# Attention: four of an item's 48 low shares computed on VectorE, and the division by the sum on ScalarE in steps of 32 columns

## The chip, the cores and the metric

The kernel runs on one core of a Trainium2 chip, as one launch. The metric is the device time of that launch in microseconds, the median of several runs. One execution was also taken by the hardware profiler; all rows below come from it. Engines in the rows: PE is TensorE (PEld its weight loads), DVE is VectorE, ACT is ScalarE, POOL is GpSimd, SP is SyncE, whose queue issues the DMAs.

## The reference

A layer of a transformer: x + layernorm(attention(layernorm(x))), then the same around a feed-forward part with experts. Only the attention matters here; four sequences of 1024 tokens, 16 heads of 32 columns.

```python
q = _rope((x @ w_q.T).reshape(Bc, Tc, H, D).transpose(0, 2, 1, 3))
k = _rope((x @ w_k.T).reshape(Bc, Tc, H, D).transpose(0, 2, 1, 3))
v = (x @ w_v.T).reshape(Bc, Tc, H, D).transpose(0, 2, 1, 3)
scores = jnp.einsum('bhqd,bhkd->bhqk', q, k) * SCALE
scores = jnp.where(tok_mask[None, None], scores, -jnp.inf)
attn = jax.nn.softmax(scores, axis=-1)
ctx = jnp.einsum('bhqk,bhkd->bhqd', attn, v)
```

The block mask comes out as causal by blocks of 64 tokens (`tok_mask`), since the dilation is one block.

## The kernel before

The stages run one after the other, with a barrier between them: projection (layer norm, q, k, v, rotation), attention, the mix with the output product and the routing, the loading of the experts' weights, the experts.

The attention stage (`attention_phase`) has 16 items: one sequence and four heads each. An item has 48 chunks, and 48 is also the number of its first-pass tiles. Queries are taken in two groups of 512 columns: group 0 has 4 chunks of keys per head (chunks 0 to 15), group 1 has 8 per head (chunks 16 to 47). A chunk is 128 keys by the 512 queries of its group, or, on the diagonal, by the last 384, 256 or 128 of them; so an item has 24 chunks of 512 columns and 8 of each narrower width. In group 1 the narrow ones are the last three of a head's eight.

Two passes are needed. The **first pass** (L715) multiplies q and k so that VectorE can take each query's largest score (L646, `reduce`); that is done for item i+1 while item i is in its second pass. The maxima of a group are written as a shift (L654, L659, L661, `write_shift`), turned by TensorE (L722), copied by ScalarE (L619, `take_shift`) and sent by DMA into the rows of q, so that the **second pass** (L732) yields scores that are already shifted. ScalarE takes their exp (L630). The product with v is to be more exact than one bfloat16 product: the upper half of each f32 probability is read in place as bfloat16 (`high_half`), and the rest, the **low share**, is probability minus upper half, written as float16 by GpSimd (L605). TensorE multiplies both with v (`with_v`, L746 and L748); v itself is held in three parts side by side, with a column of ones in front, so that a head's result has the sum of its probabilities in its first column.

At a head's end (128 in all, number m) VectorE adds the three parts out of PSUM (L667, `add_parts`), inverts the sums (L672, `invert`) and multiplies (L680, `divide`) into `ctx_sb`, which SP stores group by group.

Each engine's order is written out by hand:

- TensorE, in step n (n runs over all chunks of all items): second pass n, first pass of the same place in the next item, at two steps of an item the turn of a shift, then the product with v of chunk n - 8 (LAG is 8). Second pass n waits for exp n - 2, as there are two PSUM slots for it (SB is 2); a first pass waits until VectorE has reduced the one four places earlier (FB is 4); the product with v waits for the low share of its own chunk.
- ScalarE: exp n for n in order; behind the exps of chunks 3 and 19 of an item a shift copy.
- VectorE, in step n: the reduction of first pass n; then, where a head's last chunk was n - 9, `add_parts`; where it was n - 10, `invert`; where it was n - 11, `divide`. The shift is written behind the reductions of chunks 15 and 47.
- GpSimd: the low shares in order, each waiting for its exp. Sixteen slots hold probabilities and low shares.

The line that sets VectorE's three steps apart:

```python
finish_at = {last_chunk(m) + LAG + 1: m for m in range(8 * ITEMS)}
...
for back, step in enumerate((add_parts, invert, divide)):
    if n - back in finish_at:
        step(finish_at[n - back])
```

Of the kernel before, what the change touches and what calls it, by code (L numbers as in the profile page):

```python
# [11 lines left out]
ALU = mybir.AluOpType  # L12
ACT = mybir.ActivationFunctionType
AX_X = mybir.AxisListType.X

P = 128
# [68 lines left out]
    nc.gpsimd.tensor_tensor(shift, neg_mean, rstd, ALU.mult).then_inc(shift_ready, 1)  # L85


def make_identity(nc, eng, identity, made):

    nc.gpsimd.memset(identity[:], 0.0).then_inc(made, 1)  # L90
    eng.wait_ge(made, 1)
    nc.gpsimd.affine_select(out=identity[:], in_=identity[:], compare_op=ALU.not_equal, fill=1.0,
                            base=0, pattern=[[-1, P]], channel_multiplier=1).then_inc(made, 1)


def project_phase(nc, consts, x, w_qkv, cos_cols, sin_cols, qk_cols, v_rows):
# [13 lines left out]
    with Space(nc, "a_") as s:  # L110
        identity, norm_consts = consts.identity, consts.norm_consts
        w_raw = s.sb("w_raw", [P, NW, CT, CHUNK])
        w = s.sb("w", [P, 2, NW, CT, CHUNK], F32R)
# [4 lines left out]
        mean_var = s.sb("mean_var", [P, XB, 2])  # L118
        coef = s.sb("coef", [P, XB, 4])
# [17 lines left out]
        eps_added, rstd_ready, shift_ready = s.sem("eps_added"), s.sem("rstd_ready"), s.sem("shift_ready")  # L137
# [69 lines left out]
        @block.gpsimd  # L207
        def _(pool):
            make_identity(nc, pool, identity, id_made)
            make_norm_constants(nc, pool, norm_consts, norm_consts_made)  # L210
            nc.gpsimd.memset(v_sb[:, :, :, 0:1], 1.0).then_inc(norm_consts_made, 1)

            def coefficients(m):
                layer_norm_coefficients(nc, pool, norm_consts, mean_var[:, m % XB], coef[:, m % XB],
                                        stats_ready, eps_added, rstd_ready, shift_ready, m + 1)

            def rotate(q):
                u = q % 2
                pool.wait_ge(qk_read, 2 * q + 2)
                if q >= 2:  # L220
                    pool.wait_ge(qk_lo_ready, 2 * (q - 2) + 2)
                nc.gpsimd.tensor_tensor(rot[:, u, 0], turned[:, u, 0], turned[:, u, 1], ALU.subtract).then_inc(rotated, 1)
                nc.gpsimd.tensor_tensor(rot[:, u, 1], turned[:, u, 2], turned[:, u, 3], ALU.add).then_inc(rotated, 1)

            def third_part(m):
                u = m % 2
                pool.wait_ge(v1_ready, m + 1)
                nc.gpsimd.tensor_tensor(v_sb[:, u, :, 1 + 2 * D:1 + 3 * D], v_rest[:, u].rearrange("p (h d) -> p h d", d=D),
                                        v_sb[:, u, :, 1 + D:1 + 2 * D], ALU.subtract).then_inc(v2_ready, 1)

            for m in range(5):
                coefficients(m)
            for g in range(NG):
                for p in range(PAIRS):
                    q = PAIRS * g + p
                    if q + 5 < NT:
                        coefficients(q + 5)
                    rotate(q)
                for i in range(1, GT + 1):
                    third_part(GT * g + i - 1)  # L240

        @block.scalar
        def _(act):
            def normalise(m):
                act.wait_ge(shift_ready, m + 1)
# [191 lines left out]
def attention_phase(nc, consts, qk_cols, v_rows, aux_q, aux_k, ctx_rows):  # L437
# [4 lines left out]
    HI, D = 4, 32  # L442
    HG = C // (HI * D)
    ITEMS = B * HG
# [19 lines left out]
    FG0 = HI * GT  # L464
    assert NC == len(first) == 48 and NG == 2
    LAG, RP, SB, FB = 8, 16, 2, 4
    SHIFT1_AT, SHIFT0_AT = 3, FG0 + 3

    def last_chunk(m):
        i, g, h = m // 8, m // 4 % 2, m % 4  # L470
# [24 lines left out]
    with Space(nc, "b_") as s:  # L495
# [13 lines left out]
        parts = s.sb("parts", [P, 2, GT, D])  # L509
        recip = s.sb("recip", [P, 2, GT])  # L510
# [14 lines left out]
        lo_ready = s.sem("lo_ready")  # L525
# [5 lines left out]
        def high_half(r):  # L531
            return prob[:, r].bitcast(BF16)[:, 1::2]
# [67 lines left out]
        @block.gpsimd  # L600
        def _(pool):
            for n in range(NC * ITEMS):
                r, w = n % RP, G - P * second[n % NC][3]
                pool.wait_ge(exp_ready, n + 1)
                nc.gpsimd.tensor_tensor(p_lo[:, r, :w], prob[:, r, :w], high_half(r)[:, :w], ALU.subtract).then_inc(lo_ready, 1)  # L605

        @block.scalar
        def _(act):
            act.wait_ge(id_made, 2)
            nc.scalar.activation(identity_r[:], identity[:], ACT.Copy).then_inc(id_r_made, 1)  # L610
            act.wait_ge(aux_loaded, 32)
            n_aux = aux_q.shape[0]
            nc.scalar.activation(aux_r[0:n_aux], aux_raw[0:n_aux], ACT.Copy).then_inc(aux_ready, 1)

            def take_shift(i, g):
                act.wait_ge(shift_in_psum, NG * i + g + 1)
                if i >= 1:
                    act.wait_ge(shift_spread[g], 16 * HI * i)
                nc.scalar.activation(stage[:, g], ps_first[0:2 * HI, slot(SHIFT, NG * i + g)], ACT.Copy).then_inc(stage_ready, 1)  # L619

            take_shift(0, 0)
            take_shift(0, 1)
            for i in range(ITEMS):
# [12 lines left out]
        @block.vector
        def _(dve):
# [10 lines left out]
            def write_shift(i, g):  # L648
# [7 lines left out]
                if i >= 1:  # L656
# [4 lines left out]
                nc.vector.tensor_tensor(shiftc[:, tiles, 1:2 * HI:2], src, shiftc[:, tiles, 0:2 * HI:2].bitcast(F32),  # L661
                                        ALU.subtract).then_inc(shift_written, 1)

            def add_parts(m):
                acc = ps_ctx[:, m % 2, 0:GT * VW].rearrange("p (t w) -> p t w", w=VW)
                dve.wait_ge(pv_done, last_chunk(m) + 1)
                nc.vector.tensor_reduce(parts[:, m % 2], acc[:, :, 1:VW].rearrange("p t (a d) -> p t d a", d=D), AX_X,  # L667
                                        ALU.add).then_inc(parts_ready, 1)

            def invert(m):  # L670
                acc = ps_ctx[:, m % 2, 0:GT * VW].rearrange("p (t w) -> p t w", w=VW)
                nc.vector.reciprocal(recip[:, m % 2], acc[:, :, 0]).then_inc(recip_ready, 1)  # L672

            def divide(m):
                i, g, h = m // 8, m // 4 % 2, m % 4
                dve.wait_ge(parts_ready, m + 1)
                dve.wait_ge(recip_ready, m + 1)
                if h == 0 and i >= 2:
                    dve.wait_ge(ctx_stored[NG * (i % 2) + g], 16 * (i // 2))
                nc.vector.tensor_tensor(ctx_sb[:, i % 2, GT * g:GT * (g + 1), h * D:(h + 1) * D], parts[:, m % 2],  # L680
                                        recip[:, m % 2].unsqueeze(2).broadcast_to([P, GT, D]), ALU.mult).then_inc(ctx_ready, 1)

            for c in range(NC):
                reduce(0, c)
# [4 lines left out]
            for n in range(NC * ITEMS + LAG + 4):  # L689
                i, c = n // NC, n % NC  # L690
                if i < ITEMS - 1:
                    reduce(i + 1, c)
                for back, step in enumerate((add_parts, invert, divide)):
                    if n - back in finish_at:
                        step(finish_at[n - back])
                if i < ITEMS - 1 and c == FG0 - 1:
                    write_shift(i + 1, 0)
                if i < ITEMS - 1 and c == NC - 1:
                    write_shift(i + 1, 1)

        @block.tensor
        def _(pe):
# [32 lines left out]
            def with_v(n):  # L735
# [4 lines left out]
                    pe.wait_ge(v_loaded[u], 16 * (i // 2 + 1))  # L740
                if kt == 0 and m >= 2:
                    pe.wait_ge(recip_ready, m - 1)
                pe.wait_ge(lo_ready, n + 1)
                for t in range(t0, GT):
                    cols = slice((t - t0) * P, (t - t0 + 1) * P)
                    nc.tensor.matmul(ps_ctx[:, m % 2, t * VW:(t + 1) * VW], high_half(r)[:, cols], v3[:, u, kt, h],  # L746
# [892 lines left out]
```

## Time and profile before

| | |
|---|---|
| median of 3 runs | 2477.5 us (2474.17 to 2478.7) |
| the profiled execution | 2475.11 us, its span 2473.3 us |
| attention stage, first to last low share | about 463 to 1072 us of the span |
| GpSimd's low shares, 768 of them | 609.5 us busy |

The profile's page gives, for each group of equal instructions, the time in which at least one of them ran and the mean duration of one, and then the idle time of the engine just before them with what ended it. A window row gives its limits, its length, and then, for each engine, the busy time and the count of instructions. A timeline gives start and duration; where several instructions are merged into one row (x2), the duration is that of all. Durations overlap where an engine starts an instruction before its predecessor has ended.

### The profile page before, as it was taken

To read this page: it belongs to the slowest core of one execution; us is meant where nothing else is said; L and a number is where in the kernel's file an instruction comes from. 1 tells how busy PE (TensorE), PEld (TensorE's weight loads), DVE (VectorE), ACT (ScalarE), POOL (GpSimd) and SP (SyncE) were. 2 spreads that over 40 slices of the span, in tenths; PEclk is the share of its full clock that TensorE was granted. 3 is DMA by queue.
4 is the path that set the end of the run, shared out by engine and by line. 5 is a ranking of instruction groups with operands and counts; after the bars stand their busy time and mean duration, and the time that the engine had idled before them with its cause. 6 is when DMAs were issued, how large, how long until landed. Compare 5 with 4: busy or idle time off the path is not lost. (4 is left out here: it accounts for less than half of the span.)

```text
span 2473.3 us, 44178 instructions
## 1 busy us (share of the span) xinstructions
PE 2135.2 (86%) x14976; PEld 1746.0 (71%) x14976; DVE 1825.8 (74%) x4020; ACT 890.1 (36%) x1735; POOL 926.7 (37%) x1419
## 2 busy tenths in 40 slices
PE   6889860999999999958777199999999999999997
PEld 5767650666666666647666188888888888888885
DVE  6565630898988988736666388888888888888886
ACT  4333320366666666633333322222222222222221
POOL 3444430599999999943221000010111100011001
PEclk9999985799999999979898599999999999999999
DMA  6454442434444444126665801111111111111100
GB/s 198 162 165 154 141 138 81 111 106 133 122 114 130 111 128 117 45 85 195 185 193 166 246 6 52 52 52 51 51 51 51 51 51 47 51 51 51 47 18 30
DMA packets 198366, 246.81 MB, mean 100 GB/s; under 512 B 18758, under 2 KB 136518, under 8 KB 197548
## 3 DMA queue, kind: packets, MB, share of 16 engines
q1 hardware_dynamic: 198188, 244.67, 33.5%
q8 instruction: 83, 1.36, 0.2%
q14 instruction: 95, 0.78, 0.1%
HBM read 146.20 MB, written 96.63 MB: 98 GB/s over the span
## 5 line engine op out<-in xcount | busy, mean ns | idle before, releaser
L605 POOL TENSOR_TENSOR b_p_lo<-b_prob 128x512 f16<-128x512 f32 (+3 forms) x768 | 609.5, 831 | 101.8 <-ACT b_prob L630 101.8
L1384 ACT ACTIVATE e_h<-e_ps_h,e_b_sb 128x256 f32<-128x256 f32 x512 | 219.7, 471 | 736.8 <-PE e_ps_h L1488 730.7
L1478 PEld LDWEIGHTS e_ps_h<-e_xT,f_w 128*128 128x128 f32 x3072 | 399.2, 188 | 77.6 <-issue 54.0
L1478 PE MATMUL e_ps_h<-e_xT,f_w 128*128 128x256 f32 x3072 | 405.3, 280 | 54.2 <-DMA e_z_lo<-zm_cols 53.7
L630 ACT ACTIVATE b_prob<-b_ps_second 128x512 f32<-128x512 f32 (+3 forms) x768 | 376.3, 490 | 205.9 <-PE b_ps_second L732 188.7
L80 POOL TENSOR_TENSOR e_coef<-e_mean_var,k_norm_consts 128x1 f32<-128x1 f32 x32 | 9.5, 298 | 999.2 <-DVE e_mean_var L1450 999.2
L1507 PE MATMUL e_ps_y<-f_w,e_h_hi 128*128 128x512 f32 x1024 | 362.3, 394 | 0.0
L715 PE MATMUL b_ps_first<-b_kT,b_qT 112*128 112x512 f32 (+3 forms) x768 | 272.7, 365 | 81.1 <-DMA b_kT<-qk_cols 80.7
L732 PE MATMUL b_ps_second<-b_qT,b_kT 115*128 115x512 f32 (+3 forms) x768 | 325.4, 424 | 1.1 <-DMA b_qT<-b_stage 0.9
L746 PEld LDWEIGHTS b_ps_ctx<-b_v,b_prob 128*128 128x128 bf16 x2304 | 183.1, 98 | 196.6 <-POOL b_p_lo L605 119.8
L646 DVE TENSOR_REDUCE b_pmax<-b_ps_first 128x1 f32<-128x512 f32 (+3 forms) x512 | 284.1, 580 | 45.8 <-PE b_ps_first L715 43.7
L746 PE MATMUL b_ps_ctx<-b_v,b_prob 128*128 128x97 bf16 x2304 | 282.2, 212 | 25.4 <-POOL b_p_lo L605 13.3
L748 PE MATMUL b_ps_ctx<-b_v,b_p_lo 128*128 128x65 bf16 x2304 | 263.8, 193 | 0.0
L1507 PEld LDWEIGHTS e_ps_y<-f_w,e_h_hi 128*128 128x128 f32 x1024 | 192.4, 188 | 46.2
L715 PEld LDWEIGHTS b_ps_first<-b_kT,b_qT 112*128 112x128 f32 x768 | 152.2, 201 | 88.8 <-issue 78.3
L1422 DVE TENSOR_TENSOR e_h_lo<-e_h,e_h_hi 128x512 fp32r<-128x512 f32 x256 | 183.8, 718 | 26.7
L1507 PE MATMUL e_ps_y<-f_w,e_h_lo 128*128 128x512 f32 x512 | 203.0, 396 | 0.0
L748 PEld LDWEIGHTS b_ps_ctx<-b_v,b_p_lo 128*128 128x128 f16 x2304 | 191.9, 99 | 0.0
L404 PE MATMUL a_ps_qk<-a_xnT,a_w 128*128 128x512 f32 x768 | 183.2, 395 | 1.7 <-DVE a_xnT L325 1.7
L646 DVE TENSOR_REDUCE b_negmax<-b_ps_first 128x1 f32<-128x128 f32 (+3 forms) x256 | 118.2, 479 | 82.5 <-PE b_ps_first L715 78.4
L404 PEld LDWEIGHTS a_ps_qk<-a_xnT,a_w 128*128 128x128 f32 x768 | 143.8, 190 | 31.6 <-DVE a_xnT L325 2.1
L1416 DVE TENSOR_TENSOR e_h<-e_h,e_wk 128x256 f32<-128x256 f32 x256 | 108.0, 422 | 75.3 <-ACT e_h L1384 75.3
(146 smaller groups left out, 3638.1 us busy)
## 6 DMA issues: line engine op xcount, KB each, us to landing
qk_cols<-a_qk_sb SPq DMA_DIRECT2D x128, 256.0 KB
b_qT<-qk_cols SPq DMA_DIRECT2D x192, 128.0 KB, 2.9
b_kT<-qk_cols SPq DMA_DIRECT2D x192, 128.0 KB, 3.2
xnT_cols<-c_xnT SPq DMA_DIRECT2D x64, 256.0 KB, 3.2
e_xT<-xnT_cols SPq DMA_DIRECT2D x32, 512.0 KB, 4.6
v_rows<-a_v_sb SPq DMA_DIRECT2D x32, 388.0 KB, 3.9
b_v<-v_rows SPq DMA_DIRECT2D x16, 776.0 KB, 4.8
a_x_sb<-x SPq DMA_DIRECT2D x16, 512.0 KB, 5.8
```

Of the source, the lines that this page charges most:

```text
L404: last = nc.tensor.matmul(ps_qk[:, u, b], w[:, w_, p, c, b * P:(b + 1) * P], xnT[:, g % 2, x_, c], start=k == 0, stop=k == 3 * CT - 1)
L605: nc.gpsimd.tensor_tensor(p_lo[:, r, :w], prob[:, r, :w], high_half(r)[:, :w], ALU.subtract).then_inc(lo_ready, 1)
L630: nc.scalar.activation(prob[:, n % RP, :w], ps_second[:, n % SB, :w], ACT.Exp, scale=SCALE).then_inc(exp_ready, 1)
L646: nc.vector.tensor_reduce(out, ps_first[:, slot(FIRST, f), :w], AX_X, ALU.max, negate=True).then_inc(first_read, 1)
L715: nc.tensor.matmul(ps_first[:, slot(FIRST, f), :w], qT[0:MROW, u, h, t * P:(t + 1) * P], kT[0:MROW, u, h, k0:k0 + w], start=True, stop=Tru ...
L732: nc.tensor.matmul(ps_second[:, n % SB, :w], kT[0:KQ, u, h, kt * P:(kt + 1) * P], qT[0:KQ, u, h, g * G + t0 * P:(g + 1) * G], start=True, ...
L746: nc.tensor.matmul(ps_ctx[:, m % 2, t * VW:(t + 1) * VW], high_half(r)[:, cols], v3[:, u, kt, h], start=kt == 0 and t == 0, stop=False, sk ...
L748: last = nc.tensor.matmul(ps_ctx[:, m % 2, t * VW:t * VW + 1 + 2 * D], p_lo[:, r, cols], v3[:, u, kt, h, 0:1 + 2 * D], start=False, stop=F ...
L1384: nc.scalar.activation(h[:, f % 2, k], ps_h[:, bank(t, f), 0:G], ACT.Gelu_apprx_tanh, bias=b1_sb[:, f:f + 1]).then_inc((h0_ready, h1_ready ...
L1422: V.tensor_tensor(h_lo[:, b, 1:3], h[:, b, 1:3], h_hi[:, b, 1:3].bitcast(F32), ALU.subtract).then_inc(lo_ready, 2)
L1478: nc.tensor.matmul(ps_h[:, b, 0:G], wts.w1[:, w_, c, cols], xT[:, u, x_, c], start=first, stop=False, skip_group_check=True)
L1507: last = nc.tensor.matmul(ps_y[:, t.u, j], (h_hi, h_lo)[x_][:, b, 2, rows], wts.w2[:, w_, f], start=f == 0 and q == 0, stop=False, skip_gr ...
```

## The change

Three things are changed in the attention stage, and one in the projection.

- The low shares of chunks 19, 27, 35 and 43 of each item, the fourth of each head of group 1, all 512 columns wide, go from GpSimd to VectorE. VectorE computes the one of chunk n - 1 in step n, behind the reduction and the head-end steps. TensorE's product with v then waits on the counter of the engine that made the share.
- `divide` goes from VectorE to ScalarE: in place of one multiplication of 128x128, four ACTIVATEs (Copy with a scale read per partition) of 128x32, one for each tile of 128 queries. They stand ahead of exp n where a head's last chunk was n - 11.
- `parts` and `recip` get four buffers in place of two, and `add_parts` waits for the division of four heads earlier.
- In the projection the three counters of the layer norm's coefficients become one, `coef_steps`.

```diff
+    LO_ON_DVE = tuple(FG0 + 2 * GT * h + GT - 1 for h in range(HI))
...
         @block.gpsimd
         def _(pool):
             for n in range(NC * ITEMS):
+                if n % NC in LO_ON_DVE:
+                    continue
...
+            def divide(m):
+                i, g, h = m // 8, m // 4 % 2, m % 4
+                act.wait_ge(parts_ready, m + 1)
+                act.wait_ge(recip_ready, m + 1)
+                if h == 0 and i >= 2:
+                    act.wait_ge(ctx_stored[NG * (i % 2) + g], 16 * (i // 2))
+                for t in range(GT):
+                    last = nc.scalar.activation(ctx_sb[:, i % 2, GT * g + t, h * D:(h + 1) * D], parts[:, m % 4, t],
+                                                ACT.Copy, scale=recip[:, m % 4, t:t + 1])
+                last.then_inc(ctx_ready, 1)
+
...
                 for c in range(NC):
                     n = NC * i + c
+                    if n - 2 in finish_at:
+                        divide(finish_at[n - 2])
                     w = G - P * second[c][3]
                     act.wait_ge(second_done, n + 1)
...
+            def lo_part(n):
+                r = n % RP
+                dve.wait_ge(exp_ready, n + 1)
+                nc.vector.tensor_tensor(p_lo[:, r], prob[:, r], high_half(r), ALU.subtract).then_inc(lo_by_dve, 1)
+
             def add_parts(m):
                 acc = ps_ctx[:, m % 2, 0:GT * VW].rearrange("p (t w) -> p t w", w=VW)
                 dve.wait_ge(pv_done, last_chunk(m) + 1)
+                if m >= 4:
+                    dve.wait_ge(ctx_ready, m - 3)
...
-                for back, step in enumerate((add_parts, invert, divide)):
+                for back, step in enumerate((add_parts, invert)):
                     if n - back in finish_at:
                         step(finish_at[n - back])
+                if 0 <= n - 1 < NC * ITEMS and (n - 1) % NC in LO_ON_DVE:
+                    lo_part(n - 1)
...
-                pe.wait_ge(lo_ready, n + 1)
+                pe.wait_ge(lo_by_dve if c in LO_ON_DVE else lo_by_pool, lo_count(n))
```

On ScalarE, chunks 24 to 36 of item 0 before; b_prob are the probabilities, b_second_done is counted by the second pass, b_pv_done by the product with v:

```order
L630 ACTIVATE b_prob<-b_ps_second 128x512 [waits b_pv_done,b_second_done] x5
L630 ACTIVATE b_prob<-b_ps_second 128x384 [waits b_pv_done,b_second_done]
L630 ACTIVATE b_prob<-b_ps_second 128x256 [waits b_pv_done,b_second_done]
L630 ACTIVATE b_prob<-b_ps_second 128x128 [waits b_pv_done,b_second_done]
L630 ACTIVATE b_prob<-b_ps_second 128x512 [waits b_pv_done,b_second_done] x5
```

The same engine after the change, chunks 26 to 36; b_recip_ready is counted by VectorE's inversion:

```order
L664 ACTIVATE b_prob<-b_ps_second 128x512 [waits b_pv_done,b_second_done] x3
L664 ACTIVATE b_prob<-b_ps_second 128x384 [waits b_pv_done,b_second_done]
L664 ACTIVATE b_prob<-b_ps_second 128x256 [waits b_pv_done,b_second_done]
L664 ACTIVATE b_prob<-b_ps_second 128x128 [waits b_pv_done,b_second_done]
L664 ACTIVATE b_prob<-b_ps_second 128x512 [waits b_pv_done,b_second_done] x2
L649 ACTIVATE b_ctx_sb<-b_parts,b_recip 128x32 [waits b_recip_ready,b_parts_ready]
L649 ACTIVATE b_ctx_sb<-b_parts,b_recip 128x32 x3
L664 ACTIVATE b_prob<-b_ps_second 128x512 [waits b_pv_done,b_second_done] x3
```

The division of a head, a first ACTIVATE with the waits and three more, now stands between the exps of chunks 33 and 34.

On VectorE, reductions 27 to 34 of item 0 and what stands among them, before; b_pmax are the maxima of the first pass, b_parts the sums over the three parts of v:

```order
L646 TENSOR_REDUCE b_pmax<-b_ps_first 128x1 [waits b_first_done] x6
L667 TENSOR_REDUCE b_parts<-b_ps_ctx 128x128 [waits b_pv_done]
L646 TENSOR_REDUCE b_pmax<-b_ps_first 128x1 [waits b_first_done]
L672 RECIPROCAL b_recip<-b_ps_ctx 128x4
L646 TENSOR_REDUCE b_pmax<-b_ps_first 128x1 [waits b_first_done]
L680 TENSOR_TENSOR b_ctx_sb<-b_parts,b_recip 128x4x32 [waits b_recip_ready,b_parts_ready]
```

The same engine after the change, reductions 26 to 36 (L683 is the reduction, L711 add_parts, L716 the inversion, L704 the low share; b_ctx_ready is counted by the division):

```order
L683 TENSOR_REDUCE b_pmax<-b_ps_first 128x1 [waits b_first_done] x3
L704 TENSOR_TENSOR b_p_lo<-b_prob 128x512 [waits b_exp_ready]
L683 TENSOR_REDUCE b_pmax<-b_ps_first 128x1 [waits b_first_done] x4
L711 TENSOR_REDUCE b_parts<-b_ps_ctx 128x128 [waits b_ctx_ready,b_pv_done]
L683 TENSOR_REDUCE b_pmax<-b_ps_first 128x1 [waits b_first_done]
L716 RECIPROCAL b_recip<-b_ps_ctx 128x4
L683 TENSOR_REDUCE b_pmax<-b_ps_first 128x1 [waits b_first_done] x3
```

The division is gone from behind the reduction of step 34, and the low share of chunk 27 stands behind the reduction of step 28; the next stands behind that of step 36.

## Rows read from the trace of the kernel before

**Rows 1.** The page's part 5, costliest groups: line engine op out<-in xcount | busy us, mean ns
```profile
L605 POOL TENSOR_TENSOR b_p_lo<-b_prob 128x512 f16<-128x512 f32 (+3 forms) x768 | 609.5, 831 | 101.8 <-ACT b_prob L630 101.8
```

**Rows 2.** One window: its length, busy us of PE, PEld, DVE, ACT, POOL; granted clock
```profile
740.00:790.00 50.00, 48.51 (x519) 33.50 (x518) 45.40 (x103) 32.23 (x65) 50.00 (x63) 1.00 0.45 119
```

**Rows 3.** Waits, 350 to 1150 us: who waited for whom: total us, times, longest
```profile
PEld b_ps_ctx L746 <- POOL b_p_lo L605: 119.8, 384, 0.7
```

**Rows 4.** Attention stage by shape: xcount | busy us, mean ns | idle before it
```profile
L605 POOL TENSOR_TENSOR b_p_lo<-b_prob 128x512 f16<-128x512 f32 x384 | 390.5, 1041 | 101.8 <-ACT b_prob L630 101.8
...
L630 ACT ACTIVATE b_prob<-b_ps_second 128x512 f32<-128x512 f32 x384 | 228.9, 596 | 121.4 <-PE b_ps_second L732 116.2
...
L630 ACT ACTIVATE b_prob<-b_ps_second 128x256 f32<-128x256 f32 x128 | 49.1, 384 | 22.7 <-PE b_ps_second L732 16.8
```

**Rows 5.** Single lines: minimum/median/maximum duration in ns, first and last start, shapes
```profile
L336 DVE TENSOR_TENSOR a_qk_sb<-a_rot,a_qk_sb x64: 691/854/1108, 27.9 to 346.1; 128x512 fp32r<-128x512 f32 x64
...
L680 DVE TENSOR_TENSOR b_ctx_sb<-b_parts,b_recip x128: 281/592/1069, 472.0 to 1073.5; 128x128 f32<-128x128 f32 x128
...
L1371 POOL TENSOR_TENSOR e_x_in<-e_x_in,e_y x32: 1261/1798/1807, 1501.7 to 2469.6; 128x512 f32<-128x512 f32 x32
...
L989 ACT ACTIVATE c_expd<-c_centred x8: 214/229/230, 1138.4 to 1350.5; 128x32 f32<-128x32 f32 x8
...
L248 ACT ACTIVATE a_xn<-a_x_sb,a_coef x32: 799/816/819, 7.2 to 296.2; 128x512 f32<-128x512 f32 x32
...
L268 ACT ACTIVATE a_qk_sb<-a_rot x64: 629/632/637, 27.3 to 345.5; 128x512 fp32r<-128x512 f32 x64
```

**Rows 6.** Timeline of VectorE, one head's end and next item's begin: start us, duration us
```profile
717.29 0.69 DVE L646 TENSOR_REDUCE b_pmax<-b_ps_first 128x1 f32<-128x512 f32 x1
717.89 0.55 DVE L667 TENSOR_REDUCE b_parts<-b_ps_ctx 128x128 f32<-128x384 f32 x1
718.36 0.28 DVE L646 TENSOR_REDUCE b_pmax<-b_ps_first 128x1 f32<-128x128 f32 x1
718.56 0.17 DVE L672 RECIPROCAL b_recip<-b_ps_ctx 128x4 f32<-128x4 f32 x1
...
722.08 0.56 DVE L646 TENSOR_REDUCE b_pmax<-b_ps_first 128x1 f32<-128x384 f32 x1 [0.24 <-PE b_ps_first L715]
...
724.12 0.19 DVE L654 TENSOR_REDUCE b_negmax<-b_pmax 128x16 f32<-128x32 f32 x1
...
725.75 0.28 DVE L646 TENSOR_REDUCE b_negmax<-b_ps_first 128x1 f32<-128x128 f32 x1
...
726.41 0.41 DVE L646 TENSOR_REDUCE b_negmax<-b_ps_first 128x1 f32<-128x256 f32 x1
```

**Rows 7.** Timeline of ScalarE's shift copy and the exp after it
```profile
700.82 0.59 ACT L619 ACTIVATE b_stage<-b_ps_first 8x512 fp32r<-8x512 f32 x1
...
701.31 0.57 ACT L630 ACTIVATE b_prob<-b_ps_second 128x512 f32<-128x512 f32 x1
```

**Rows 8.** Timeline, the stage's first steps, where TensorE waits for an exp
```profile
462.23 1.03 ACT L630 ACTIVATE b_prob<-b_ps_second 128x512 f32<-128x512 f32 x2
...
462.88 0.58 PE L732 MATMUL b_ps_second<-b_qT,b_kT 115*128 115x256 f32 x1
```

**Rows 9.** Timeline: a second pass, its exp, and the first pass's reduction in the same step
```profile
720.40 0.48 PE L732 MATMUL b_ps_second<-b_qT,b_kT 115*128 115x512 f32 x1
...
720.91 0.60 ACT L630 ACTIVATE b_prob<-b_ps_second 128x512 f32<-128x512 f32 x1 [0.40 <-PE b_ps_second L732]
...
721.15 0.69 DVE L646 TENSOR_REDUCE b_pmax<-b_ps_first 128x1 f32<-128x512 f32 x1 [0.63 <-PE b_ps_first L715]
```

**Rows 10.** Timeline of TensorE: second passes of three narrow steps and the next
```profile
701.58 0.42 PE L732 MATMUL b_ps_second<-b_qT,b_kT 115*128 115x384 f32 x1
...
702.26 0.36 PE L732 MATMUL b_ps_second<-b_qT,b_kT 115*128 115x256 f32 x1
...
703.38 0.48 PE L732 MATMUL b_ps_second<-b_qT,b_kT 115*128 115x512 f32 x1
```

More of the change, by code:

```diff
@@ L85, in layer_norm_coefficients, with row_coefficients @@
     nc.gpsimd.tensor_tensor(shift, neg_mean, rstd, ALU.mult).then_inc(shift_ready, 1)
+def row_coefficients(nc, pool, norm_consts, mean_var, coef, stats_ready, coef_steps, m):
+    neg_half, eps, neg_one = (norm_consts[:, k:k + 1] for k in range(3))
+    var_eps, neg_mean, rstd, shift = (coef[:, k:k + 1] for k in range(4))
+    pool.wait_ge(stats_ready, m + 1)
+    nc.gpsimd.tensor_tensor(var_eps, mean_var[:, 1:2], eps, ALU.add)
+    nc.gpsimd.tensor_tensor(neg_mean, mean_var[:, 0:1], neg_one, ALU.mult).then_inc(coef_steps, 1)
+    pool.wait_ge(coef_steps, 3 * m + 1)
+    nc.gpsimd.tensor_tensor(rstd, var_eps, neg_half, ALU.pow).then_inc(coef_steps, 1)
+    pool.wait_ge(coef_steps, 3 * m + 2)
+    nc.gpsimd.tensor_tensor(shift, neg_mean, rstd, ALU.mult).then_inc(coef_steps, 1)
 def make_identity(nc, eng, identity, made):
@@ L136, in project_phase @@
         bn_ready, stats_ready = s.sem("bn_ready"), s.sem("stats_ready")
-        eps_added, rstd_ready, shift_ready = s.sem("eps_added"), s.sem("rstd_ready"), s.sem("shift_ready")
+        coef_steps = s.sem("coef_steps")
         xn_ready = s.sem("xn_ready")
@@ L213, in coefficients @@
             def coefficients(m):
-                layer_norm_coefficients(nc, pool, norm_consts, mean_var[:, m % XB], coef[:, m % XB],
-                                        stats_ready, eps_added, rstd_ready, shift_ready, m + 1)
+                row_coefficients(nc, pool, norm_consts, mean_var[:, m % XB], coef[:, m % XB], stats_ready, coef_steps, m)
             def rotate(q):
@@ L244, in normalise @@
             def normalise(m):
-                act.wait_ge(shift_ready, m + 1)
+                act.wait_ge(coef_steps, 3 * (m + 1))
                 if m >= 2:
@@ L466, in attention_phase, with lo_count @@
     LAG, RP, SB, FB = 8, 16, 2, 4
+    LO_ON_DVE = tuple(FG0 + 2 * GT * h + GT - 1 for h in range(HI))
     SHIFT1_AT, SHIFT0_AT = 3, FG0 + 3
+    def lo_count(n):
+        i, c = n // NC, n % NC
+        on_dve = sum(1 for j in LO_ON_DVE if j <= c)
+        return i * len(LO_ON_DVE) + on_dve if c in LO_ON_DVE else i * (NC - len(LO_ON_DVE)) + c + 1 - on_dve
     def last_chunk(m):
@@ L508, in attention_phase @@
         p_lo = s.sb("p_lo", [P, RP, G], F16)
-        parts = s.sb("parts", [P, 2, GT, D])
-        recip = s.sb("recip", [P, 2, GT])
+        parts = s.sb("parts", [P, 4, GT, D])
+        recip = s.sb("recip", [P, 4, GT])
         ctx_sb = s.sb("ctx_sb", [P, 2, TT, W])
@@ L524, in attention_phase @@
         second_done, exp_ready = s.sem("second_done"), s.sem("exp_ready")
-        lo_ready = s.sem("lo_ready")
+        lo_by_dve, lo_by_pool = s.sem("lo_by_dve"), s.sem("lo_by_pool")
         pv_done = s.sem("pv_done")
@@ L602, in _ @@
             for n in range(NC * ITEMS):
+                if n % NC in LO_ON_DVE:
+                    continue
                 r, w = n % RP, G - P * second[n % NC][3]
                 pool.wait_ge(exp_ready, n + 1)
-                nc.gpsimd.tensor_tensor(p_lo[:, r, :w], prob[:, r, :w], high_half(r)[:, :w], ALU.subtract).then_inc(lo_ready, 1)
+                nc.gpsimd.tensor_tensor(p_lo[:, r, :w], prob[:, r, :w], high_half(r)[:, :w], ALU.subtract).then_inc(lo_by_pool, 1)
         @block.scalar
@@ L634, in _ @@
                         take_shift(i + 1, 0)
+            for n in range(NC * ITEMS, NC * ITEMS + LAG + 4):
+                if n - 2 in finish_at:
+                    divide(finish_at[n - 2])
         @block.vector
@@ L666, in add_parts @@
                 dve.wait_ge(pv_done, last_chunk(m) + 1)
-                nc.vector.tensor_reduce(parts[:, m % 2], acc[:, :, 1:VW].rearrange("p t (a d) -> p t d a", d=D), AX_X,
+                if m >= 4:
+                    dve.wait_ge(ctx_ready, m - 3)
+                nc.vector.tensor_reduce(parts[:, m % 4], acc[:, :, 1:VW].rearrange("p t (a d) -> p t d a", d=D), AX_X,
                                         ALU.add).then_inc(parts_ready, 1)
@@ L671, in invert @@
                 acc = ps_ctx[:, m % 2, 0:GT * VW].rearrange("p (t w) -> p t w", w=VW)
[L672 to L681, printed above, removed]
+                nc.vector.reciprocal(recip[:, m % 4], acc[:, :, 0]).then_inc(recip_ready, 1)
             for c in range(NC):
```

## The prediction

> **What bounds the kernel now.** Only the attention stage changes, so I looked for what sets its pace. The page's costliest groups come first: GpSimd's low shares (L605), 768 of them, keep that engine busy for 609.5 us [rows 1], and the windows show it at 50.00 of every 50 us [rows 2], while TensorE, VectorE and ScalarE stand at 48.5, 45.4 and 32.2. GpSimd is the bound: 609.5 / 16 = 38.1 us per item. The view of waits agrees: TensorE's product with v waits for L605 for 119.8 us [rows 3], so its 48.5 is less full than it looks.
>
> What the reader needs next are the links between the engines, since the change ties them in a new way. Count the steps of an item 0 to 47. In step n TensorE issues second pass n (which waits for exp n-2), first pass n, and the product with v of chunk n-8 (which waits for low share n-8). ScalarE does exp n after second pass n; VectorE reduces first pass n. A head ends at chunk L = 3, 7, 11, 15, 23, 31, 39 or 47; VectorE adds its parts behind reduce L+9, inverts behind reduce L+10, and until now divides behind reduce L+11.
>
> **What is removed and added.** GpSimd loses 64 full-width low shares, four per item. One occupies it for 390.5 / 384 = 1.02 us [rows 4], so 4.1 us per item go. VectorE gains them, with two SBUF operands. The nearest row is L336, subtractions of that width from SBUF: 0.69 us at least, median 0.85, 1.11 at most [rows 5]. VectorE instructions in line start about 0.08 us before their predecessor ends (0.69 long, 0.60 apart [rows 6]), so 0.62 us each plus a wait w for the GpSimd operation in progress. For w: L680, which also reads two SBUF operands, beside these same GpSimd operations, has 281 / 592 / 1069 ns [rows 5], typically 0.3 of waiting and at most 0.79. I take 0.35, as these low shares fall among the longest GpSimd operations; bounds 0 and 0.79. The other side of it: L1371 on GpSimd takes 1.26 us at its shortest and 1.80 in the median, beside VectorE's work in the last stage [rows 5]. So a low share on VectorE takes back up to 0.54 us from GpSimd, 2.2 per item, and GpSimd's own demand falls to 38.1 - 4.1 + 2.2 = 36.2 us per item.
>
> The Trainium skill, Perfetto Trace Analysis, section Optimizing Scalar/DVE Operations, warns that GpSimd and VectorE share an SBUF read port, held as a lock, so that moving work between these two might not help. The rows just named show such waits in both directions; if a low share took its whole 0.69 us back, GpSimd would need 38.1 - 4.1 + 2.8 = 36.8 us per item, and the first rival below would give 2457, not 2447.
>
> VectorE loses eight divisions per item (L680, median 0.59): 8 x (0.59 - 0.08) = 4.1 us out, 4 x 0.97 = 3.9 in; its load stays.
>
> ScalarE gains 8 x 4 ACTIVATEs of 128x32 per item, with a scale read per partition. L989, 128x32 without one, has a median of 0.229 us; L248, with a scale and a bias per partition, takes 0.816 against 0.632 for L268 with neither: 0.09 for each [rows 5]. So 0.32 us alone; ACTIVATEs in line overlap by 0.10 (one of 0.59, the next 0.49 after its start [rows 7]): 0.22 each, **0.88 per head**, 7 us per item. ScalarE had 17.8 of 50 us idle [rows 2], 13.6 per item; the load is bearable. What counts is where they stand.
>
> **The new wait.** The four stand ahead of exp L+11 and wait for the reciprocal of step L+10. Behind them in ScalarE's queue are exp L+11 and all later ones. TensorE's second pass L+13 waits for exp L+11; behind it stands first pass L+13; VectorE's reduce L+13 waits for that; and the next head's reciprocal stands behind this reduce on VectorE. This closes a ring: reciprocal, four ACTIVATEs, exp L+11, second and first pass L+13, reduces up to the next head's L+10, reciprocal. Before, only the shift copies (two per item) made ScalarE wait for VectorE's work, and TensorE could run ahead of VectorE by four PSUM slots.
>
> The price of a turn: reciprocal to ScalarE 0.03, as from the end of a second pass to its exp (720.40 + 0.48 to 720.91 [rows 9]), and the four 0.88, together 0.91. Exp 0.60 at 512, 0.38 at 256 columns [rows 4]. End of exp to second pass 0.05 (462.23 + 0.60 to 462.88 [rows 8]), second pass to reduce 0.75 (720.40 to 721.15 [rows 9]): 0.80. Reduces 0.60, 0.47, 0.33 and 0.20 for 512, 384, 256 and 128 columns, add 0.47, reciprocal 0.17 [rows 6], low share 0.97. A late head, from exp 34 to exp 42: exp 0.60, hand-over 0.80; on VectorE reduce 36 0.60, low share 0.97, reduces 37 to 40 0.47 + 3 x 0.60, add 0.47, reduce 41 0.20, reciprocal 0.17, together 4.7; then 0.91: **7.0 us**. An early head, from exp 14 to exp 18: 0.38, 0.80, on VectorE 0.60 + 0.47 + 0.20 + 0.17, 0.91: **3.5 us**. Of GpSimd's 38.1 us the 24 wide chunks of an item take 24.5, and the three narrow ones of each head 13.6 / 8 = 1.7; so the eight chunks of a late head take 6.8 us now, and 6.3 with one moved, the four of an early one 2.7. So the ring is the slower on either. All eight turns of an item, by the step of the exp that they reach:
> - 18: 3.5; 22: 5.0 (a low share and a 384 reduce in it); 26: 3.5; 34 and 42: 7.0 each.
> - 2 of the next item: 8.5, a late turn with the writing of the shift between reduces 47 and 0 in it, 1.63 us from 724.12 to 725.75 [rows 6].
> - 10: 5.8; here TensorE's own steps 4 to 8 are the longer way, 1.80 us for three narrow ones (701.58 to 703.38) and 0.7 for each of two wide ones, an estimate from the 384-wide 0.68 (701.58 to 702.26) [rows 10].
> - 14: 3.3, in the same way.
>
> The sum is 43.6 us. I take 0.6 off: the 1.63 contains waits for GpSimd, which will be less busy, and the hand-over is shorter where passes are narrow. **43.0 us against 38.1, +4.9 per item.**
>
> The ring lasts while there are first passes, from step 14 of item 0 to step 42 of item 14: 14.6 items, +72 us. Against it: GpSimd, no longer some five chunks behind when the ring ends, has 4.5 us less to finish; item 15 has 1.9 us less on GpSimd; the very last division takes 0.98 (3 x 0.22 + 0.32) for 0.28, +0.7. Net +66. The profiled execution took 2475.1 us (span 2473.3), 2.4 below the median of 2477.5; 2475.1 + 66 = 2541, by the median **2543**. At nothing I cost the counter coef_steps (the same instructions and waits), and SP's store, which waits for the last division of a group at most some microseconds longer: the loads behind it are for two items on, an item's time ahead of need.
>
> **The rivals.** *The relief wins.* If each reciprocal is there before ScalarE comes to it, GpSimd stays the bound at 36.2: 16 x 1.9 = 31 us less, **2447**. For it: GpSimd is the only full engine. Against it: the ring is made of true dependences and would have to be 7 us per item shorter than its rows; it decides where the eight turns sum to under 36.2. Chance 0.08. *The ring costs what the relief gives.* With w at 0 (-1.4) and a per-partition scale free (0.13 an ACTIVATE, -2.9) the turns sum to 38.7: +9 - 6, **2480**. Both at their ends: 0.05. *The ring is longer.* ACTIVATEs that do not overlap (0.32 each, +3.1 per item) and w at 0.79 (+1.8): 14.6 x 9.8 - 6 = +137, **2615**. TensorE, more often idle, may also lose the granted clock of 1.00, the 2.4 GHz level, that it has [rows 2]; a 256-wide second pass took 0.58 at the stage's start against 0.36 later [rows 8, 10], and some 9 us of the eight turns are TensorE's. Chance 0.14.
>
> **How the numbers follow.** The forecast has 0.73, from 2500 to 2590: the lower end is two thirds of the way to the second rival's terms (40.1 per item, +23), the upper has the ACTIVATEs apart in full (46.1 per item, +111). That is the range; it leaves out the first two rivals and the far part of the third, about 0.2. A measurement here tells 0.2% (5 us) from no change. Faster 0.08, same 0.05, slower 0.87.
>
> **What would show it.** In the profile after: an item takes 43 us; GpSimd is busy some 42 of 50 us; TensorE hardly waits for low shares; ScalarE's first ACTIVATE of each four waits for the reciprocal, and TensorE's second pass for exp; a low share on VectorE takes near 1.0 us and four ACTIVATEs 0.9. I am wrong if GpSimd stays full, or if the reciprocals are there before ScalarE is.

## The result and the profile after

The change made the kernel slower: 2622.0 us (2619.43 to 2624.61) against 2478.1 (2474.17 to 2481.17), ratio 1.0582 [1.0563, 1.0601]. The forecast had the sign and +66 us; it became +144, 32 us above the upper end of the range.

All of it lies in the attention stage. The exps span 603.9 us in the kernel before (462.2 to 1066.1) and 752.1 us after (460.7 to 1212.8). From the first exp of item 0 to that of item 15 an item takes 37.8 us before and 47.5 after; the ring was forecast at 43.0. The costliest groups of the page, after, with the same columns as [rows 1]:

```profile
L626 POOL TENSOR_TENSOR b_p_lo<-b_prob 128x512 f16<-128x512 f32 (+3 forms) x704 | 579.7, 847 | 277.0 <-ACT b_prob L664 271.4
...
L649 ACT ACTIVATE b_ctx_sb<-b_parts,b_recip 128x32 f32<-128x32 f32 x512 | 122.6, 310 | 133.7 <-DVE b_recip L716 133.5
```

GpSimd (L626) is no longer the bound: it waits for exps for 271.4 us, of which 101.6 lie ahead of its first low share. ScalarE's divisions wait for VectorE's reciprocals (L716) for 133.5 us. The same window as [rows 2]:

```profile
740.00:790.00 50.00, 39.84 (x411) 29.70 (x412) 36.99 (x76) 32.48 (x88) 37.89 (x46) 0.93 0.33 92
```

No engine is full, which is what a ring of waits looks like, and TensorE's granted clock is 0.93 where it was 1.00 [rows 2]. The waits after, 350 to 1300 us:

```profile
POOL b_p_lo L626 <- ACT b_prob L664: 271.4, 242, 101.6
ACT b_ctx_sb L649 <- DVE b_recip L716: 133.5, 119, 3.2
...
PEld b_ps_second L769 <- ACT b_prob L664: 119.3, 89, 2.3
PE b_ps_second L769 <- ACT b_prob L664: 118.0, 103, 2.1
DVE b_pmax L683 <- PE b_ps_first L752: 113.9, 110, 1.7
```

These are the ring's links: reciprocal to ScalarE, exp to second pass, first pass to reduction. The wait of [rows 3] falls from 119.8 to 15.0 us.

Two stretches of one turn show what the forecast lacked. ScalarE, then VectorE:

```profile
863.08 0.96 ACT L649 ACTIVATE b_ctx_sb<-b_parts,b_recip 128x32 f32<-128x32 f32 x4 [1.86 <-DVE b_recip L716]
863.95 0.52 ACT L664 ACTIVATE b_prob<-b_ps_second 128x256 f32<-128x256 f32 x2
...
866.67 0.96 ACT L649 ACTIVATE b_ctx_sb<-b_parts,b_recip 128x32 f32<-128x32 f32 x4 [0.31 <-DVE b_recip L716]
867.53 0.57 ACT L664 ACTIVATE b_prob<-b_ps_second 128x512 f32<-128x512 f32 x1
```

```profile
869.85 0.69 DVE L683 TENSOR_REDUCE b_pmax<-b_ps_first 128x1 f32<-128x512 f32 x1 [0.69 <-PE b_ps_first L752]
870.46 1.42 DVE L704 TENSOR_TENSOR b_p_lo<-b_prob 128x512 f16<-128x512 f32 x1
871.80 2.34 DVE L683 TENSOR_REDUCE b_pmax<-b_ps_first 128x1 f32<-128x384 f32 x4
```

The four ACTIVATEs occupy ScalarE for 0.87 us (863.08 to 863.95; forecast 0.88). The low share (L704) takes 1.42 where the sum had 0.97 + 0.08. TensorE's second passes in the same turn, and granted clocks (the number before the last two) around them:

```profile
864.36 0.50 PE L769 MATMUL b_ps_second<-b_qT,b_kT 115*128 115x512 f32 x1 [2.12 <-ACT b_prob L664]
...
866.12 0.78 PE L769 MATMUL b_ps_second<-b_qT,b_kT 115*128 115x512 f32 x1
...
867.71 0.78 PE L769 MATMUL b_ps_second<-b_qT,b_kT 115*128 115x512 f32 x1
...
871.75 0.48 PE L769 MATMUL b_ps_second<-b_qT,b_kT 115*128 115x512 f32 x1
```

```profile
865.30:868.30 3.00, 3.00 (x26) 2.26 (x22) 1.97 (x5) 2.23 (x7) 2.21 (x4) 0.57 0.03 5
871.00:874.00 3.00, 3.00 (x35) 2.11 (x34) 3.00 (x5) 1.86 (x4) 3.00 (x5) 1.00 0.90 236
844.00:847.20 3.20, 2.77 (x25) 2.27 (x25) 0.92 (x4) 2.44 (x7) 2.53 (x4) 0.69 0.02 5
848.90:851.40 2.50, 2.50 (x23) 2.10 (x22) 1.27 (x4) 1.56 (x5) 1.76 (x2) 0.50 0.73 194
```

After TensorE has stood for 2.12 us (until 864.36) the clock falls, and from 866.12 on the 512-wide pass takes 0.78 instead of 0.48, at a granted clock of 0.57: mostly the 1.2 GHz level. At the item's begin (844 to 851) it falls as well, there behind two waits of 1.25 and 1.16 us close together. TensorE hardly pauses in these stretches, so the ring now runs through its slower passes.

### The profile page after: what moved, and what is told of

It is laid out like the page before. It is cut to its first block and busy times, and to the rows that moved or that the text cites. A ratio compares the mean times of both kernels' runs of the same rounds, so it can differ in the third digit from the quotient of the medians.

```text
span 2619.0 us, 44686 instructions
## 1 busy us (share of the span) xinstructions
PE 2165.4 (83%) x14976; PEld 1795.2 (69%) x14976; DVE 1848.7 (71%) x3956; ACT 982.3 (38%) x2247; POOL 897.5 (34%) x1355
## 5 line engine op out<-in xcount | busy, mean ns | idle before, releaser
L626 POOL TENSOR_TENSOR b_p_lo<-b_prob 128x512 f16<-128x512 f32 (+3 forms) x704 | 579.7, 847 | 277.0 <-ACT b_prob L664 271.4
L769 PE MATMUL b_ps_second<-b_qT,b_kT 115*128 115x512 f32 (+3 forms) x768 | 357.4, 466 | 118.0 <-ACT b_prob L664 118.0
L664 ACT ACTIVATE b_prob<-b_ps_second 128x512 f32<-128x512 f32 (+3 forms) x768 | 360.8, 485 | 141.2 <-PE b_ps_second L769 129.4
L683 DVE TENSOR_REDUCE b_pmax<-b_ps_first 128x1 f32<-128x512 f32 (+3 forms) x512 | 279.8, 579 | 114.2 <-PE b_ps_first L752 113.9
L752 PE MATMUL b_ps_first<-b_kT,b_qT 112*128 112x512 f32 (+3 forms) x768 | 289.5, 387 | 80.7 <-DMA b_kT<-qk_cols 80.3
L783 PE MATMUL b_ps_ctx<-b_v,b_prob 128*128 128x97 bf16 x2304 | 308.6, 223 | 1.3 <-POOL b_p_lo L626 1.2
L783 PEld LDWEIGHTS b_ps_ctx<-b_v,b_prob 128*128 128x128 bf16 x2304 | 201.2, 105 | 138.8 <-issue 92.8
L785 PE MATMUL b_ps_ctx<-b_v,b_p_lo 128*128 128x65 bf16 x2304 | 286.0, 203 | 0.0
L769 PEld LDWEIGHTS b_ps_second<-b_qT,b_kT 115*128 115x128 f32 x768 | 163.3, 213 | 133.3 <-ACT b_prob L664 119.3
L683 DVE TENSOR_REDUCE b_negmax<-b_ps_first 128x1 f32<-128x128 f32 (+3 forms) x256 | 121.1, 485 | 133.6 <-PE b_ps_first L752 131.5
L785 PEld LDWEIGHTS b_ps_ctx<-b_v,b_p_lo 128*128 128x128 f16 x2304 | 212.2, 106 | 0.0
L649 ACT ACTIVATE b_ctx_sb<-b_parts,b_recip 128x32 f32<-128x32 f32 x512 | 122.6, 310 | 133.7 <-DVE b_recip L716 133.5
```

The costliest lines, as they stand in the source:

```text
L683: nc.vector.tensor_reduce(out, ps_first[:, slot(FIRST, f), :w], AX_X, ALU.max, negate=True).then_inc(first_read, 1)
L752: nc.tensor.matmul(ps_first[:, slot(FIRST, f), :w], qT[0:MROW, u, h, t * P:(t + 1) * P], kT[0:MROW, u, h, k0:k0 + w], start=True, stop=Tru ...
L769: nc.tensor.matmul(ps_second[:, n % SB, :w], kT[0:KQ, u, h, kt * P:(kt + 1) * P], qT[0:KQ, u, h, g * G + t0 * P:(g + 1) * G], start=True, ...
L785: last = nc.tensor.matmul(ps_ctx[:, m % 2, t * VW:t * VW + 1 + 2 * D], p_lo[:, r, cols], v3[:, u, kt, h, 0:1 + 2 * D], start=False, stop=F ...
```

## The experiments

All ratios are to the kernel before, on the same chip. "The late division" is the division of the change, moved behind more exps.

**One half at a time.** The division alone; the low shares alone; the change with the division ahead of exp L+15; that division alone.

```diff
 e1, e4
+    LO_ON_DVE = ()
 e2: divide as in the kernel before, on VectorE
+    for back, step in enumerate((add_parts, invert, divide)):
 e3, e4
-    if n - 2 in finish_at:
-        divide(finish_at[n - 2])
+    if n - 6 in finish_at:
+        divide(finish_at[n - 6])
```

> The division on ScalarE as in the change, all 768 low shares on GpSimd. Ring theory (reciprocal, four ACTIVATEs, exp, second and first pass, reductions, reciprocal): the turns of an item lose only the four low shares of 1.33 us, 47.5 - 4 x 1.25 = 42.5 us per item, still over GpSimd's 38.1: about 2540 us, ScalarE still waiting on the reciprocal. Load theory (what ScalarE does more slows its exps, wherever it stands): nearly all of the loss stays, 2600 us or more. Port theory (low shares on VectorE and GpSimd block each other): the loss is gone, 2478 us.

> The four low shares on VectorE as in the change, the division on VectorE as before. Ring theory: no ring; what counts is each engine's own demand: GpSimd 36.2 us per item, VectorE 34.6 + 4 x 1.25 = 39.6 with its waits for GpSimd, so VectorE becomes the bound: 2480 to 2510 us. Load theory: 2447 us (GpSimd relieved, ScalarE untouched). Port theory: 2600 us or more.

> The whole change, but the four ACTIVATEs stand four exps later (ahead of exp L+15 in place of exp L+11). Same work on every engine. Ring theory: the reciprocal is long there when ScalarE comes to it, the ring is open, and GpSimd (36.2 us per item) or VectorE (35.5) is the bound again: 2440 to 2465 us, faster than before. Load theory: no change from the changed kernel, 2620 us. Port theory: no change either.

> The division on ScalarE, four exps later, all low shares on GpSimd. Ring theory: GpSimd at 38.1 us per item is the bound as before, 2478 us (2473 to 2483). Load theory: 2540 us or more. Port theory: 2478 us.

Measured: e1 2589.1 us, 1.0439 [1.042, 1.0458]; e2 2450.9, 0.9885 [0.9867, 0.9902]; e3 2467.6, 0.9961 [0.9949, 0.9973]; e4 2566.8, 1.036 [1.0343, 1.0377]. The window of 740 to 790 us in e2, then e3:

```profile
740.00:790.00 50.00, 48.17 (x559) 36.07 (x558) 49.69 (x112) 34.53 (x70) 50.00 (x60) 1.00 0.58 150
```

```profile
740.00:790.00 50.00, 47.35 (x528) 34.71 (x528) 47.29 (x97) 39.70 (x111) 47.75 (x59) 1.00 0.40 107
```

The low shares by themselves are a gain of 28 us, with GpSimd still full: 36.2 us per item, as worked out ahead. The 2480 to 2510 that I had expected of e2 by the ring theory missed: VectorE was not at 39.6 us per item, as three of its four low shares took 0.68 us there. The division is what costs. The whole change with the same ACTIVATEs four exps later is 154 us faster than the change, so neither ScalarE's load nor the ACTIVATEs as such matter, only their place. Where ScalarE waits for a reciprocal 119 times in the change (133.5 us), it does so once in e3 (4.2 us). e1 came out 49 us above the ring's 2540. e4's ring is open as e3's is (one such wait, 4.4 us), but e4 stayed slow, at a time that the load theory (2540 or more) would give. What holds it up is taken up below; for e1 the same makes up most of the 49 us (2.6 us of 15 items, 39 us, as an estimate).

**Two exps later.** The same edit with n - 4.

> The whole change with the four ACTIVATEs ahead of exp L+13, two exps later than in the change and two earlier than in the late division (2468 us). Theory ring: between heads of four chunks the reciprocal (step L+14 of the former head) no longer depends on the exp that stands behind the ACTIVATEs, and a turn of eight chunks loses two reduces, 7.4 - 1.3 = 6.1 us, under the 6.3 us that eight chunks take with the late division: the ring is open, 2465 to 2485 us. Rival: each exp of distance brings the same: half-way between the change and the late division, 2545 us.

Measured 2449.7 us, 0.9888 [0.9871, 0.9904], faster than both kernels and than the 2465 to 2485 expected; 36.4 us per item.

```profile
740.00:790.00 50.00, 48.61 (x547) 35.73 (x547) 45.94 (x98) 40.32 (x109) 49.01 (x60) 1.00 0.54 144
```

Two exps of distance open the ring altogether (two waits for a reciprocal, 5.1 us); it is not a gradual gain. It gives the 2447 of the prediction's first rival within 3 us, since GpSimd is then nearly the bound (49.01 of 50 us). Over e3 it gains another 18 us. Its low shares on VectorE take 0.94 us in the median against 1.42; that they find GpSimd in another phase, and that this is the whole difference, was not tried.

```profile
L704 DVE TENSOR_TENSOR b_p_lo<-b_prob x60: 680/943/1196, 514.1 to 1037.8; 128x512 f16<-128x512 f32 x60
```

**A shorter link.** One ACTIVATE for a head, at the change's place. It scales all four tiles by the first one's reciprocal, so its result is not the attention's; only its time is of use:

```diff
-    for t in range(GT):
-        last = nc.scalar.activation(ctx_sb[..., GT * g + t, ...], parts[:, m % 4, t], ACT.Copy, scale=recip[:, m % 4, t:t + 1])
+    nc.scalar.activation(ctx_sb[..., GT * g:GT * (g + 1), ...], parts[:, m % 4], ACT.Copy, scale=recip[:, m % 4, 0:1])
```

> The change, with one ACTIVATE of 128x128 per head in place of four of 128x32; it divides all four row tiles by the sums of the first one. Theory ring: the ring loses three pitches of 0.217 us and its one ACTIVATE is some 0.2 us longer: about 0.45 us less in each of eight turns, 3.6 us per item, 2622 - 15 x 3.6 = 2568 us; if with TensorE's shorter idle time the lower granted clock goes too (the passes of steps 5 to 7 and 26 to 27), up to 2.6 us per item more, 2530 us. Rival: what counts is the wait for the reciprocal, not what stands behind it on ScalarE: above 2610 us.

Measured 2522.7 us, 1.018 [1.0163, 1.0197], near the 2530 expected for the case that the lower clock goes too. The link is 0.31 us (801.72 to 802.03) instead of 0.86, so eight turns lose 4.4 us; the item fell by 6.8, from 47.7 to 40.9 (items 2 to 12, from ACTIVATE to ACTIVATE). The window:

```profile
740.00:790.00 50.00, 42.60 (x477) 31.19 (x477) 42.94 (x90) 31.64 (x71) 44.01 (x54) 1.00 0.44 119
```

```profile
801.72 0.40 ACT L648 ACTIVATE b_ctx_sb<-b_parts,b_recip 128x128 f32<-128x128 f32 x1 [0.34 <-DVE b_recip L714]
802.03 0.53 ACT L662 ACTIVATE b_prob<-b_ps_second 128x256 f32<-128x256 f32 x2
```

The ring is still closed (ScalarE waits for the reciprocal), but the granted clock is back at 1.00: it does not fall in items 2 to 14, while in the change it falls twice in each of them. The 2.4 us left over are what the slower passes had cost: six of the eight turns fall by 0.2 to 0.6 us, but the one to step 34 falls from 8.3 to 6.8 and the one to step 10 from 7.4 to 5.1, and these two hold the slower passes of the change.

**The shift at step 6.** e3, with the shift's pass three steps later.

```diff
-    SHIFT1_AT, SHIFT0_AT = 3, FG0 + 3
+    SHIFT1_AT, SHIFT0_AT = 6, FG0 + 3
```

> The whole change with the division four exps later, and the second shift pass of an item (and ScalarE's copy of it) at step 6 in place of step 3. With the late division (2468 us, 37.6 us per item) TensorE waits some 2.1 us at step 3 for the shift that VectorE writes. Theory: that wait is all that holds the item above GpSimd's 36.2: 36.4 us per item, 2450 us, between 2445 and 2456. Rival: VectorE's own load (47.3 of 50 us) or the wait for it moves along: 2468 us, within 0.2%.

Measured 2463.0 us, 0.9946 [0.9929, 0.9962]; 37.2 us per item instead of 37.6. The wait at step 3 goes, but only 5 us come back, nearer to the rival: the time was mostly not in that wait. What holds e3 at 37.6 us stays open.

**Why the late division alone is slow.** Its timeline at an item's boundary, VectorE, GpSimd and TensorE:

```profile
849.32 5.15 DVE L696 CAST b_shiftc<-b_negmax 128x16 fp32r<-128x16 f32 x1
854.51 0.18 DVE L698 TENSOR_TENSOR b_shiftc<-b_negmax,b_shiftc 128x16 fp32r<-128x16 f32 x1
```

```profile
844.63 9.81 POOL L626 TENSOR_TENSOR b_p_lo<-b_prob 128x128 f16<-128x128 f32 x13
857.99 1.88 POOL L626 TENSOR_TENSOR b_p_lo<-b_prob 128x512 f16<-128x512 f32 x2 [3.55 <-ACT b_prob L664]
```

```profile
855.03 1.09 PE L759 MATMUL b_ps_first<-b_identity_r,b_shiftc 128*128 128x128 f32 x4 [3.69 <-DVE b_negmax L683]
...
856.50 0.78 PE L769 MATMUL b_ps_second<-b_qT,b_kT 115*128 115x512 f32 x1
```

A copy of 128x16, 0.18 us when alone, lasts 5.15 us and ends at 854.47, 0.03 us after GpSimd's row of low shares has run dry (844.63 + 9.81). TensorE's shift pass waits for it and for a reduction that stands behind it on VectorE, and the next 512-wide pass takes 0.78 us, as at the lower clock. In e1 the copy takes 3.3 us, 2.6 more than in the change. Four runs went into this: the copy as an operation with two inputs (e5 on e4, e7 on e1), and e4 with VectorE's division kept too, or with one or two spare products.

```diff
 e5, e7
-    nc.vector.tensor_copy(shiftc[:, tiles, 0:2 * HI:2], src).then_inc(shift_hi_made, 1)
+    nc.vector.tensor_tensor(shiftc[:, tiles, 0:2 * HI:2], src, src, ALU.max).then_inc(shift_hi_made, 1)
 e9, as a third step of a head's end
+    nc.vector.tensor_tensor(spare[:], parts[:, m % 4], recip[:, m % 4]..., ALU.mult)
 e10: c == 28; e12: c in (28, 40)
+    nc.vector.tensor_tensor(spare[:], identity[:], identity[:], ALU.mult)
```

> All low shares on GpSimd, the division on ScalarE four exps later, and the first copy of the shift written as an operation with two inputs (the larger of a value and itself) in place of a copy. In the late division alone (2567 us) one such copy per item, 128x16, took 5.15 us and ended 0.03 us after GpSimd's queue of low shares had run dry. Theory lock: the copy gets at SBUF only when GpSimd pauses, and a two-input operation gets in after the low share in progress, as L661 of before did (0.97 us): the item is GpSimd's 38.1 us again, 2478 us, between 2470 and 2500. Rival spread: TensorE's shift pass waits for VectorE as such, or the four ACTIVATEs cost on ScalarE wherever they stand: 2567 us stays. Third: any operation of VectorE from SBUF to SBUF starves there: 2567 us too, but with the two-input operation at 5 us.

> The division on ScalarE at the place of the change, all low shares on GpSimd, and the copy of the shift with two inputs. In the division alone (2589 us) the copy took 3.33 us per item. Theories ring and lock: the copy falls to under 1 us and the turn with the shift in it by 2.4 to 2.9 us, so 15 x 2.4 to 2.9 less: 2545 to 2553 us, which is the ring without the starved copy, still well above 2478. Rival: the copy's wait is hidden or the wait comes with any form: 2589 us.

> The late division alone (2567 us; all low shares on GpSimd), with VectorE's old division kept as well, at its old step, into a tile that nobody reads: 8 more operations from SBUF to SBUF per item on VectorE, 4 us of work. Theory: in the kernels in which VectorE has such an operation every few steps (before, low shares alone, the change), GpSimd's low shares in line overlap by 35 to 40 ns and the copy of the shift waits for one of them; where it has none, they overlap by 41 to 50 ns and the copy waits until the queue runs dry. So with more work on VectorE the copy falls from 5.15 us to under 1 us, GpSimd is the bound again, and the time falls to 2478 to 2495 us. Rival: the copy starves because it comes while GpSimd has a queue of chunks of this place of the item, whatever went ahead: 5 us stays, 2567 us or more.

> The late division alone with one more operation of VectorE per item, a 128x128 product from SBUF to SBUF behind reduce 28, 19 steps ahead of the starved copy, into a tile that nobody reads. Theory as in the run beside this one, in its strongest form: one such operation is enough as long as GpSimd's queue doesn't run dry between: the copy falls under 1 us, 2480 to 2500 us. Rival: it acts only on the next low share or two: the copy stays at 5 us, 2567 to 2575 us.

> The late division alone with two more operations of VectorE per item, the 128x128 product behind reduces 28 and 40. In all runs so far an operation of VectorE from SBUF to SBUF that came when GpSimd had done 14 or fewer low shares in line since its last pause or since VectorE's last such operation waited for the one or two in progress; with 16 or more in line it waited until the queue ran dry (in the run with one more operation 17 stood between it and the starved copy). Theory run length: the second product comes after about 10 and the copy after about 7, so the copy falls to under 1 us and the time from 2583 to 2480 to 2500 us. Rival: only VectorE's own operations of the last few steps on the same data, or the place in the item, matter: the copy stays at 5.2 us and the time at 2583 us or above.

Measured: e5 2569.1, 1.0372 [1.0354, 1.0389]; e7 2588.8, 1.0446 [1.0429, 1.0464]; e9 2477.8, 0.9999 [0.9989, 1.0009]; e10 2582.9, 1.0426 [1.0408, 1.0443]; e12 2563.6, 1.035 [1.0324, 1.0376]. The two-input form starves just the same (5.2 and 3.4 us). With more work on VectorE, e9, the copy takes 0.49 us and the kernel is back at the time of before, 89 us faster than e4 with the same ACTIVATEs at the same place, so e4's loss is not ScalarE's load; GpSimd is full again (50.00 of 50 us):

```profile
835.47 0.49 DVE L697 CAST b_shiftc<-b_negmax 128x16 fp32r<-128x16 f32 x1
836.00 0.96 DVE L699 TENSOR_TENSOR b_shiftc<-b_negmax,b_shiftc 128x16 fp32r<-128x16 f32 x1
```

One product 17 low shares ahead of the copy leaves it at 5.2 us. (e10 is 16 us slower than e4, but their attention stages differ by 3 us; where the rest comes from was not followed up.) With the second one, 5 or 6 ahead, the late copy gets in after the low share in progress, as expected, but the other copy of the item, the one behind reduce 15, now has 15 low shares in line ahead of it and starves in its place, so that the time is not regained. VectorE, then GpSimd, in e12:

```profile
763.08 0.50 DVE L697 CAST b_shiftc<-b_negmax 128x16 fp32r<-128x16 f32 x1
...
774.06 6.08 DVE L697 CAST b_shiftc<-b_negmax 128x16 fp32r<-128x16 f32 x1
```

```profile
761.52 18.58 POOL L627 TENSOR_TENSOR b_p_lo<-b_prob 128x512 f16<-128x512 f32 x25
```

Counted over the traces of the kernel before, the change and all twelve runs, of VectorE's copies and two-input operations from SBUF to SBUF that met a low share in progress: of 1436 that came with 14 low shares or fewer in line (since GpSimd's last pause or VectorE's last such operation, the one in progress counted), all but one waited for the low share in progress or one more; of 90 that came with 15 or more, every one waited for 4 to 8 of them, up to 6.24 us. A reduction from SBUF to SBUF is not such an operation: in e4 one of 0.19 us (849.10) stands right ahead of the copy that starves. Why it turns there is open. In the expectation of e9 it was the overlap of neighbouring low shares that told the two apart; e9 and e10 contradict that (over the last five ahead of the copy, 40 to 42 ns in the mean where it got in, 38 in e10 where it starved).

## Why the prediction was right in direction and wrong in size

- **The bound before, the relief, the ring: as forecast.** e2 has GpSimd at 36.2 us per item, the figure worked out; e3 and e11, which differ from the change by the place of the ACTIVATEs alone, show that the ring is the whole loss. Its turns were too short in the sum, by the two terms below.
- **The ACTIVATEs: right.** 0.217 us apart, 0.86 for four (0.88 forecast). From reciprocal to the first it takes 0.09, not 0.03.
- **The wait w of a low share on VectorE: mis-sized.** I took 0.35 from the median of L680 [rows 5]; it measured 1.42 - 0.69 = 0.73 in three of the four, near the bound of 0.79, and 1.20 - 0.69 = 0.51 in the fourth. In 62 of 64 cases it met the first low share of GpSimd after a pause: the late exps set both engines going together. Three times 0.73 - 0.35 and once 0.51 - 0.35 make 1.3 us of the item.
- **The granted clock: left at nothing in the forecast's sum**, named only in the third rival. In the turn to 34, 0.88 us instead of 0.05 pass from exp to second pass, and the turn to 10 took 7.4 us instead of 5.8 (means of items 2 to 12; 5.1 in e6, whose clock stays at 1.00 in these items and whose link is 0.55 shorter). That is 2.5 us of the item, which agrees with the 2.4 that e6 gave back beyond its shorter link, and with the 1.3 above makes up 3.8 of the 4.1 by which the eight turns exceed their sum (47.7 against 43.6). This is the step that failed and took the time out of the range: 14.6 items of 2.5 us are 36 us, and the result lies 32 above the upper end. TensorE's idle time and its slower passes are both in the ring, so each lengthens the other.
- **The 0.6 us taken off the sum** did not show.
- 4.5 us per item (47.5 against 43.0) over 14.6 items are 66 of the 79 us between forecast and result. The rest lies mostly at the two ends: item 0 was 10.1 us longer than before (43.6 against 33.5), of which I had some 3.5, and item 15, which I had some 6 us shorter, was 1.7 longer (39.2 against 37.5). The third rival had nearly the total, 2615, but by luck: two thirds of its price were ACTIVATEs that do not overlap, and they do.
- **coef_steps at nothing: no run speaks against it**: e9 carries it and has the time of before, and the change's first exp comes at 460.7 us against 462.2.

The rule of the Trainium skill, Perfetto Trace Analysis, section Optimizing Scalar/DVE Operations, that moving work between GpSimd and VectorE might not help, did not come true here: e2, which does only that, gains 1.15%. Waits that agree with the lock that it gives as the reason are seen: in the change the low share on VectorE takes 0.73 us longer than at its shortest. The Trainium skill, SBUF — State Buffer, section SBUF: two separate sides, says that of a GpSimd operation and a VectorE operation with two SBUF inputs (or in a two-port mode) whichever starts first holds the shared pair of ports for its whole instruction and the other blocks. The operations of e5 and e7 with two inputs, which waited for up to eight low shares, agree with blocking, and show that the loser isn't always next.

## What to carry to other kernels

Before moving a step onto an idle engine, follow what its queue makes wait behind it, and place it so far behind its input that the input is old when the engine arrives; here two exps of distance were worth 172 us. Price a ring at the lower granted clock too, since a ring makes TensorE stand. And if VectorE touches SBUF only now and then beside a busy GpSimd, look at how long its smallest operations last.

## What the runs showed of the hardware that was not expected

A 128x16 copy of VectorE beside an unbroken row of GpSimd operations took 3.1 to 6.2 us (e1, e4, e10, e12) where it otherwise took 0.2 to 1.0; adding eight operations of VectorE per item to e4 (e9) removed that and 89 us. In the change TensorE's 512-wide passes took 0.78 us instead of 0.48 soon after 2.1 us of idle time, while behind the waits of 1.4 us at steps 36 and 44 of the same item they kept their 0.48. Behind the two waits of 1.25 and 1.16 us at the item's begin the clock fell too; in e6, where the waits at these places were 1.6 us and 1.2 and 0.6 us, it did not.
